# Two paired attention stages get an instruction order of their own on each engine, and the expanded keys move from GpSimd to ScalarE

**Trace summary.** One profiled execution on the slowest core, in us unless ns is written; L12 is line 12 of the kernel. 1 busy time (PEld: TensorE's weight loads), 2 busy tenths in 40 slices (PEclk: granted clock), 3 DMA queues, 4 the chain that ended last, 5 costly groups with the idle time before them and its releaser, 6 DMA issues.

```text
span 274.9 us, 5843 instructions
## 1 busy us (share of the span) xinstructions
PE 239.8 (87%) x2348; PEld 212.6 (77%) x2348; DVE 142.2 (52%) x377; ACT 88.1 (32%) x242; POOL 94.8 (34%) x99
## 2 busy tenths in 40 slices
PE   8988988999898999699899979988999999999520
PEld 8886877889696888598799979877888988885200
DVE  0166935658735766734747685363486342222105
ACT  0838742314533014522532132203323323332100
POOL 5035001294011397021266122216556655522110
PEclk9999999799999999999999999999999999999955
DMA  7703995006001006000000000253999499920126
GB/s 270 290 2 114 364 407 212 0 0 228 4 2 26 0 0 231 0 2 26 1 0 2 1 2 2 66 167 103 356 371 381 115 303 362 399 93 29 32 56 240
DMA packets 13379, 36.15 MB, mean 131 GB/s; under 512 B 1924, under 2 KB 6100, under 8 KB 13092
## 3 DMA queue, kind: packets, MB, share of 16 engines
q1 hardware_dynamic: 10420, 30.82, 31.1%
q0 software_dynamic: 1776, 3.25, 3.7%
q10 hardware_dynamic: 1152, 1.65, 1.7%
HBM read 32.13 MB, written 3.59 MB: 130 GB/s over the span
## 4 chain that ended last, share of the span: by engine, by line
PE 56%; DVE 15%; issue 12%; POOL 9%; ACT 4%; DMA 3%; POOLq 0%; DVEq 0%; ACTq 0%
PE banks L1483 8%; PE banks L1550 6%; PE banks L1361 4%; PE banks L1677 4%; PE banks L1500 3%; POOL parts L679 3%; PE banks L1709 3%; PE banks L1671 3%; PE banks L1570 2%; PE banks L1340 2%; PE banks L1351 2%; PE banks L1440 2%; POOL experts L619 2%; PE banks L1383 2%; PE banks L1471 2%
## 5 line engine op out<-in xcount | busy, mean ns | idle before, releaser
L679 POOL DMA_INDIRECT parts<-front,entry_rows x18 | 19.4, 1075 | 33.1 <-DVE front L1290 32.8
L1483 PE MATMUL banks<-experts,front 96*96 96x208 f32 x160 | 30.1, 347 | 0.6 <-DVE experts L1064 0.6
L1483 PEld LDWEIGHTS banks<-experts,front 96*96 96x96 f32 x160 | 26.8, 168 | 3.2 <-DVE experts L1064 1.0
L1064 DVE TENSOR_TENSOR experts<-banks,constants 96x416 f32<-96x416 f32 x40 | 21.4, 580 | 11.3 <-PE banks L1483 5.9
L619 POOL TENSOR_TENSOR experts<-experts 96x416 f32<-96x416 f32 x20 | 22.4, 1127 | 13.3 <-DVE experts L1064 13.3
L574 POOL TENSOR_TENSOR rstd_a<-variance_a,constants 128x2 f32<-128x2 f32 (+1 forms) x8 | 6.9, 859 | 54.7 <-DVE variance_a L950 36.3
L1677 PE MATMUL banks<-probs_by_key,experts 128*128 128x112 f32 x192 | 25.5, 283 | 0.0
L1677 PEld LDWEIGHTS banks<-probs_by_key,experts 128*128 128x128 f32 x192 | 22.6, 192 | 1.7
L1351 PE MATMUL banks<-constants 128*128 128x96 f32 x188 | 23.4, 277 | 0.0
L1351 PEld LDWEIGHTS banks<-constants 128*128 128x128 f32 x188 | 22.1, 192 | 0.4 <-issue 0.2
L673 POOL DMA_INDIRECT front<-moe_in,entry_rows x19 | 18.1, 951 | 11.6 <-issue 5.3
(11 more groups left out here) (211 smaller groups left out, 443.1 us busy)
## 6 DMA issues: line engine op xcount, KB each, us to landing
experts<-wgu SPq DMA_DIRECT2D x16, 576.0 KB, 7.7
experts<-wgu SPq DMA_DIRECT2D x6, 768.0 KB, 6.3
experts<-wdn SPq DMA_DIRECT2D x16, 288.0 KB, 6.6
patches<-xp SPq DMA_DIRECT2D x6, 384.0 KB, 5.3
experts<-wdn SPq DMA_DIRECT2D x1, 2304.0 KB, 13.1
front<-fw SPq DMA_DIRECT2D x1, 1840.0 KB, 7.0
front<-fw SPq DMA_DIRECT2D x1, 776.0 KB, 8.9
attended<-xp SPq DMA_DIRECT2D x2, 384.0 KB, 7.3
```

Of the source, the lines that this page charges most:

```text
L679: pool.indirect_dma_start(parts, bass.IndirectOffsetOnAxis(ent_rows[rows_of(j), 1, j:j + 1], 0), xy[rows_of(j), j * D:j * D + D], None).th ...
L1064: last = dve.tensor_tensor(w.tmp[:, n % 2, m], eo, turn[:, m].unsqueeze(2).to_broadcast([C, 2, GI, S]), ALU.mult)
L1483: last = mm(w.ps[(2, 3, 0)[n % 3]][0:C, CT * e:CT * e + CT], wqk2[:, k, (n + 4) % 5, e, :], real(w.fTb, k), start=(k == 0), stop=(k == 1))
```

**Old kernel.**

| what | value |
|---|---|
| time, median of 3 runs | 278.55 us |
| the profiled execution's own time | 276.76 us |
| its span in the trace | 274.9 us |
| busy: TensorE, VectorE, GpSimd, ScalarE | 239.8, 142.2, 94.8, 88.1 us |
| first paired stage, 48.48 to 89.07 us | 40.59 us, TensorE busy 37.35 |
| second paired stage, 89.07 to 132.24 us | 43.17 us, TensorE busy 38.05 |
| B(2), B(3) and routing, 132.24 to 190.00 us | 57.76 us, TensorE busy 54.11 |
| experts and the final sum, 190.00 to 274.90 us | 84.90 us, TensorE busy 67.81 |

**Task.**

```python
h = h + attention1(layernorm(h))                # A: 12 heads of 16, causal, biases on q, k, v and the projection
z = layernorm(h)
u = rms_norm(z) * norm1_w
x2 = z + attention2(rope(u))                    # B: 12 query heads, 3 key/value heads of 64, causal
moe_in = rms_norm(x2) * norm2_w
h = h + x2 + moe(moe_in)                        # 16 experts, the best 2 of each token, hidden width 384
```

**Patch.** Each engine gets an explicit order for the two paired stages in place of the common alternation.

- TensorE does the turns (transposes) of A(g+2) before B(g)'s last query product, A's score products right behind B's (they stood behind the transposes of B's probabilities), and the turns of B(g+1) behind A's attention products. `keep_busy` shrinks from 14 to 8 matmuls in b4(1), from 7 to 0 in b7(0) and b7(1), and from 10 to 0 in b1(2). b1(3) now stands behind b2(2).
- VectorE runs A's first normalisation after B's first rope product, A's row maxima between B's subtraction and B's row sums, A's subtraction after B's probabilities, A's division inside b6 and the copy of B's logits inside A's statistics. `choose(0)` moves from before to after b2(2).
- ScalarE writes B's expanded keys (`keys`, which B(2) and B(3) already used); GpSimd's two multiplications go.
- B's turned rows for the router get a buffer of their own, so that the next group's turned rows don't overwrite them.

The diff, cut to its core:

```diff
-PHASES, A_FIRST = 8, 3
-LEAD = (("A", 0), ("B", 0), ("B", 1))
-FOLLOW = (("A", 1), ("A", 2), ("A", 3))
+PHASES = 8
...
         zeros = sb("zeros", [128, D])
+        routed = sb("rows_to_route", [128, 2 * GT * 128])
...
             w.fTb = carve(2 * GT * 128, C)
+            w.fTr = routed[0:C, :] if s else w.fTb
             w.qr_all = carve(2 * R * CT).rearrange("p (e i r q) -> p e i r q", e=2, i=GI, r=R)
...
-        def stages(a_phases, b_phases):
-            phases = {"A": a_phases, "B": b_phases}
-            for (stage, g), (other, other_g) in zip(LEAD, FOLLOW):
-                order = [(n, what) for n in range(1, PHASES + 1) for what in ((stage, g), (other, other_g))]
-                for n in range(1, PHASES + 1):
-                    at = 2 * n - 2
-                    if stage == "B" and n == A_FIRST:
-                        order[at], order[at + 1] = order[at + 1], order[at]
-                    if stage == "A" and n == A_FIRST:
-                        order[at - 1], order[at] = order[at], order[at - 1]
-                for n, (what, group) in order:
-                    phases[what][n - 1](group)
+        def lead(phases):
+            order = [(n, g) for n in range(PHASES) for g in range(2)]
+            order[3], order[4] = order[4], order[3]
+            for n, g in order:
+                phases[n](g)
...
             def b2(g):
...
                 for n in range(5):
+                    if n == 1 and g < 2:
+                        a1(g + 2)
                     pool.wait_ge(rope_mul, g * 5 + (n + 1))
...
                     pool.tensor_tensor(to, w.tmp[:, n % 2, :, 0], w.tmp[:, n % 2, :, 1], ALU.add).then_inc(rope_add, 1)
-                    if n == 0 and g < 2:
-                        pool.wait_ge(rope_add, g * 5 + 1)
-                        for e in range(2):
-                            last = pool.tensor_tensor(
-                                w.kbd2[:, e], w.kr[:, e].unsqueeze(2).to_broadcast([C, GI, G, S]),
-                                const("group_of_row", C).unsqueeze(1).unsqueeze(3).to_broadcast([C, GI, G, S]),
-                                ALU.mult)
-                        last.then_inc(kbd2_ready, 1)
...
-            stages([a1, a2, a3, a4, nothing, nothing, nothing, a8],
-                   [b1, b2, nothing, nothing, nothing, b6, nothing, nothing])
-            for phase in (b1, b2):
-                phase(2)
-                phase(3)
+            lead([a1, a2, a3, a4, nothing, nothing, nothing, a8])
+            for g in range(2):
+                b2(g)
+                a2(g + 2)
+                a3(g + 2)
+                a4(g + 2)
+                b6(g)
+                a8(g + 2)
+            b2(2)
+            b1(3)
+            b2(3)
...
             def b7(g):
...
                 act.wait_ge(mt_done, g + 1)
-                act.activation(w.fTb, w.ps[1][0:C, :], ACT.Copy).then_inc(mt_ready, 1)
+                act.activation(w.fTr, w.ps[1][0:C, :], ACT.Copy).then_inc(mt_ready, 1)
...
-            stages([nothing, a2, a3, a4, a5, nothing, a7, nothing], [b1, b2, b3, b4, b5, b6, b7, nothing])
-            b1(2)
+            lead([nothing, a2, a3, a4, a5, nothing, a7, nothing])
+            b1(0)
+            for g in range(2):
+                b2(g)
+                keys(g)
+                a2(g + 2)
+                a3(g + 2)
+                b3(g)
+                b4(g)
+                a4(g + 2)
+                b5(g)
+                a5(g + 2)
+                b6(g)
+                b1(g + 1)
+                a7(g + 2)
+                b7(g)
+            b2(2)
+            b1(3)
+            keys(2)
             gate_exp(0)
-            b1(3)
-            b2(2)
-            keys(2)
+            b2(3)
             copy_ranks()
-            b2(3)
             keys(3)
...
         def _(dve):
-            def layer_stats(g, n, src, ready):
+            def layer_stats(g, n, src, ready, meanwhile=nothing):
                 for t in range(GT):
...
                 last.then_inc(ve_ready[n], 1)
+                meanwhile(g - 2)
                 dve.wait_ge(rs_ready[n], g + 1)
...
-            def softmax(g, n, w, rows):
-                s3 = w.s3
-                banks = [w.ps[(1 if n == 0 else 0) + t][0:rows, 0:12 * S].rearrange("p (h k) -> p h k", h=12)
-                         for t in range(GT)]
+            def logits_of(n, w, rows):
+                return [w.ps[(1 if n == 0 else 0) + t][0:rows, 0:12 * S].rearrange("p (h k) -> p h k", h=12)
+                        for t in range(GT)]
+            def row_max(g, n, w, rows):
                 for t in range(GT):
                     dve.wait_ge(s_done[n], g * GT + (t + 1))
-                    dve.tensor_reduce(mx[w.s][0:rows, 12 * t:12 * t + 12], banks[t], AX.X, ALU.max)\
+                    dve.tensor_reduce(mx[w.s][0:rows, 12 * t:12 * t + 12], logits_of(n, w, rows)[t], AX.X, ALU.max)\
                        .then_inc(max_ready[n], 1)
+            def less_max(g, n, w, rows):
                 for t in range(GT):
                     dve.wait_ge(max_ready[n], g * GT + (t + 1))
-                    last = dve.tensor_tensor(s3[:, 12 * t:12 * t + 12, :], banks[t],
+                    last = dve.tensor_tensor(w.s3[:, 12 * t:12 * t + 12, :], logits_of(n, w, rows)[t],
                                              mx[w.s][0:rows, 12 * t:12 * t + 12].unsqueeze(2).to_broadcast([rows, 12, S]),
...
                 last.then_inc(sub_ready[n], 1)
+            def softmax(g, n, w, rows):
+                row_max(g, n, w, rows)
+                less_max(g, n, w, rows)
...
                                   ALU.add).then_inc(h1_ready, 1)
-                layer_stats(g, 1, w.hB, h1_ready)
+                layer_stats(g, 1, w.hB, h1_ready, b8 if g >= 2 else nothing)
                 if g >= 2:
...
             def b2(g):
...
                 for n in range(5):
+                    if n == 1 and g < 2:
+                        a1(g + 2)
                     dve.wait_ge(eo_done, g * 5 + (n + 1))
...
             def b3(g):
                 softmax(g, 1, B[g], 104)
+                row_max(g + 2, 0, A[g + 2], 128)
                 weigh(g)
+                less_max(g + 2, 0, A[g + 2], 128)
...
                 dve.tensor_scalar(ve[1][:, :], ms[:, :], 1.0 / D, RMS_EPS, ALU.mult, ALU.add).then_inc(ve_ready[3], 1)
+                if g < 2:
+                    a6(g + 2)
                 dve.wait_ge(rs_ready[3], g + 1)
...
-            stages([a1, nothing, a3, a4, a5, a6, nothing, a8], [nothing, b2, b3, b4, b5, b6, nothing, b8])
+            lead([a1, nothing, a3, a4, a5, a6, nothing, a8])
+            for g in range(2):
+                b2(g)
+                a3(g + 2)
+                b3(g)
+                b4(g)
+                b5(g)
+                a5(g + 2)
+                b6(g)
+                a8(g + 2)
+            b2(2)
             choose(0)
-            b2(2)
             b2(3)
...
             def b1(g):
                 w = B[g]
-                keep_busy(w.ps[0], (9, 0, 10, 0)[g])
+                if g == 0:
+                    keep_busy(w.ps[0], 9)
+                elif g < 3:
+                    pe.wait_ge(x2_ready, g * 2)
                 pe.wait_ge(u_ready[0], g + 1)
...
                         pe.wait_ge(rope_mul, g * 5 + (n - 2))
+                    if g < 2 and n == 4:
+                        a2(g + 2)
+                    if g == 3 and n == 4:
+                        ranks(0)
                     for e in range(2):
...
                 else:
-                    keep_busy(w.ps[3], (0, 14, 4, 0)[g])
+                    keep_busy(w.ps[3], (0, 8, 4, 0)[g])
                 pe.wait_ge(p2_ready, g + 1)
...
             def b7(g):
                 w = B[g]
-                keep_busy(w.ps[1], (7, 7, 0, 8)[g])
+                keep_busy(w.ps[1], (0, 0, 0, 8)[g])
                 turned(w.ps[1], w.u, lambda t: (u_ready[1], g * GT + t + 1)).then_inc(mt_done, 1)
...
                     for k in range(2):
-                        last = mm(w.ps[2][:, E * t:E * t + E], w.fTb[:, 256 * k + 128 * t:256 * k + 128 * t + 128],
+                        last = mm(w.ps[2][:, E * t:E * t + E], w.fTr[:, 256 * k + 128 * t:256 * k + 128 * t + 128],
                                   wr[:, k, :], start=(k == 0), stop=(k == 1))
...
-            stages([a1, a2, a3, a4, a5, a6, a7, a8], [b1, b2, b3, b4, b5, b6, b7, b8])
-            b1(2)
+            lead([a1, a2, a3, a4, a5, a6, a7, a8])
+            b1(0)
+            for g in range(2):
+                b2(g)
+                a3(g + 2)
+                b3(g)
+                a4(g + 2)
+                b4(g)
+                b5(g)
+                a5(g + 2)
+                b6(g)
+                a6(g + 2)
+                b1(g + 1)
+                a7(g + 2)
+                b7(g)
+                a8(g + 2)
+                b8(g)
+            b2(2)
             b1(3)
-            b2(2)
-            ranks(0)
             b2(3)
...
             b3(3)
```

**After the run.** The edit saved 3.5% of the run time.

| | before | after |
|---|---|---|
| median | 278.16 us (277.65 to 279.08, 4 runs) | 268.1 us (267.5 to 270.53, 4 runs) |
| ratio to before, 95% interval | | 0.9652 (0.9609 to 0.9696) |
| span of the profiled execution | 274.9 us | 265.6 us |
| TensorE busy, share of the span | 239.8 us, 87% | 232.0 us, 87% |

A forecast was written before the change was run, and what follows sets the result against it. It took in-order TensorE's fillers and open waits in the paired stages as the slack: about 8 us off the second, 3 off the first, 1.5 back, making 9.5, taken as 8. Predicted 270.5 us, range 266.5 to 275.0.

The forecast's parts named there:

- rope chain: Second paired stage: the chain, lengthened by 2.41 us of key expansion on GpSimd, no longer makes TensorE wait; about 1.3 us.
- The second stage, forecast at 8 us: Second paired stage, 43.17 us before: savings less the copy of B's probabilities sum to about 8 us.
- the 30.7 us of needed work: Second paired stage on TensorE: about 30.7 us of its 43.17 us is needed work, the rest filler and idle.
- A's scores under B's softmax: Second stage: A's scores run under B's softmax in place of six fillers, saving about 1.3 us.
- A's earlier exponential: Second stage: A's exponential is ready earlier, saving 1.1 us of a 1.21 us idle.
- the open copy of B's probabilities: Second stage, before b5: B's probabilities must be copied with nothing left between, costing about 0.6 us.
- 1.1 + 4 us: Second stage: needed turns replace 1.80 us of filler (1.1); 2.37 us filler, 1.12 us wait and moved turns go (4).
- The wait of 1.12 us: Second stage, at the end of the 2.37 us filler: goes because B(2)'s turns are already done; within the 4 us.
- The first stage, forecast at 3 us: First paired stage: patch products stand where the second has fillers, so about 3 us gained, 1 us the wait at its end.
- What was given back, forecast at 1.5 us: Behind the stages: b1(3) and its copy now stand open in front of b2(3), costing 1.5 us.
- the cut for new waits: Whole kernel: 8 us taken in place of 9.5 us, since new waits appear in a tighter order.
- The way to the other side: Both stages: VectorE becomes the limit and TensorE without fillers gets a lower clock; about 281 us; slower by over 0.5% 0.06.

**Why the prediction was right.**

The forecast was 270.5 us (266.5 to 275.0), and the kernel took 268.1 us.

**The main cause.** What went is the time in which TensorE waited for VectorE and ScalarE, or covered such a wait with matmuls that nobody reads. Idle and filler together fell from 5.0 to 1.8 us in the first paired stage (3.24 + 1.80 to 1.82 + 0) and from 12.6 to 5.1 us in the second (5.12 + 7.48 to 3.09 + 2.02). TensorE's needed work hardly changed: without fillers and without what a lower clock added, it is 33.8 us in both kernels in the first stage, and 30.6 and 29.8 us in the second, out of which the turns of B(3), 0.64 us, moved behind it. The new order puts products of the other attention, or of the next group, into the waits, and only then can the fillers go. Two runs separate this. The old order with the new, smaller filler counts took 279.4 and 280.1 us, against 278.1 us of before: there the fillers only turned into waits (1.06 us became 2.40, 1.12 became 3.32). The new order with the old counts took 272.24 us, 2.3% under before. The order, with the keys on ScalarE as part of it, brings 6 us by itself, and taking out the fillers, which cover few waits by then, 3.3 us more.

**The keys.** The order needs that move. With the new order and the new filler counts, but the two multiplications that expand the keys back on GpSimd, right behind A's reciprocal root, the kernel took 274.99 us, only 1.7% under before and 1.8% above the changed kernel. The forecast counted the move as one part of a rope chain worth 1.3 us in the second stage, because it took 2.41 us off GpSimd. The run showed another reason, which the forecast didn't have: VectorE's normalisation beside the multiplications took 2.48 us in place of 0.67, and TensorE waited 1.81 us longer in each stage. Whether the move would have gained anything in the old order was not run.

**Which moves carry it.** Of the three reorderings that were undone one at a time, turning the next group's rows inside the stage, and not at its end, is the largest: without it the kernel was 1.1% (3.2 us) slower than the changed one, with waits of 0.65 and 1.01 us back in each stage. With A's scores and maxima put back behind B's transposes the stages were 0.56 and 2.46 us longer, part of it a lower clock, and with A's first turns put back the first was 1.03 us longer. The times resolve neither of these two, only the traces do. The effects overlap and don't add up, and the other moves on VectorE were not undone by themselves.

**The second stage, forecast at 8 us** (its terms add up to 8.2, and the 30.7 us of needed work to 30.6). It measured 6.72 us, and 8.2 without the 1.5 us that a stretch of granted clock at 0.50 cost there in the profiled execution. By parts of the stage:

- From the value products to the start of B's scores: 15.60 us before, 14.66 after, 0.9 us less. The forecast had 1.3 us for the rope chain, so this term was over-sized: one wait of 1.07 us before A's first turns stands in place of three of 0.61 + 0.68 + 0.39 us. The chain of waits leads to it through VectorE's first normalisation of A, which now lies between two of B's rope products.
- From the end of that part to A's transposes: 11.50 us before, 9.58 after, 1.9 us less. The forecast had 1.3 us for A's scores under B's softmax and 1.1 us for A's earlier exponential, less 0.6 us for the open copy of B's probabilities: 1.8 us. The wait of 1.21 us for the exponential is gone, and the new one for the copy is 0.56 us.
- From A's transposes to the end of A's attention products: 6.15 us before, 7.71 after. The lower clock accounts for 1.5 of these 1.6 us of loss, and the forecast did not have it in this sum.
- From there to the next value products: 9.92 us before (122.32 to 132.24 us), 4.50 after (116.81 to 121.31 us), 5.4 us less, the largest part. The forecast had 1.1 + 4 us for it. The early turns of B(2) make the two fillers of 1.80 and 2.37 us needless. The wait of 1.12 us, which the forecast put down to them too, stood before the turns of B(3) and went because these moved behind the stage; it is part of what was given back.

**The first stage, forecast at 3 us.** It measured 4.97 us. 1.7 us of that is the clock, which in the profiled execution of before fell in this stage; 3.3 are left. The wait of 1.01 us at its end, for the copy of the next group's turns, is gone as forecast.

**What was given back, forecast at 1.5 us.** The turns and their copy now standing before the last group's products cost 1.63 us, read as the growth of the stretch behind the stages. In the trace of after the turns start 1.62 us ahead of the products, 1.01 us of it a wait for the copy.

**What was luck.** The terms before the cut for new waits came to 9.5 us, and the spans differ by 9.3. Each stage by itself was off by more (4.97 against 3, 6.72 against 8): the clock fell in the first stage in before and in the second in after, which moved 1.7 and 1.5 us and nearly cancels in the sum. The cut to 8 us was for new waits, of which 0.38 us in each stage came, before B's turns for the router.

**The way to the other side.** The forecast named VectorE as the new limit and a lower clock without fillers, at 281 us. Neither decided the time: VectorE still ends the waits of 1.07, 1.00 and 0.38 us in the second stage, but it is busy 24.1 of the stage's 36.45 us, and the mean granted clock is 0.968 as before. But a long wait can bring the lower clock. Where the fillers went without the order, a 3.32 us wait was followed by a clock of 0.50, and that kernel was no faster than before.

TensorE's busy share would have told nothing: it is 87% in both kernels, since fillers count as busy. The Trainium skill says in "Perfetto Trace Analysis", Identifying the Most-Contended Engine, that matmul busy share is not a good measure of how close a kernel is to the roofline; its reason is pipelining, and these traces add fillers as a second one.

**What to carry to other kernels.**

Count filler matmuls as waits, not as work: what an in-order TensorE can win in a stage by reordering is at most idle plus filler, and it is won by moving an independent product into the wait first and taking the filler out second. The best candidates are operations whose inputs have been ready for long, such as the next group's transposes; they may need a buffer of their own, as the router's rows did here. When each engine has its own order, check which operations of VectorE and GpSimd on SBUF then fall side by side.

**What the hardware showed that was not expected.**

VectorE's pair of 128x192 normalisations took 0.67 us alone and 2.48 us beside two GpSimd multiplications of together 2.42 us, in both paired stages, and each of the two ended about 0.1 us behind a GpSimd one (in the second stage 97.44 and 98.64 us against 97.32 and 98.52). Two rope products of VectorE, which read PSUM, took 1.08 us beside the same multiplications in the kernel before, and 1.08 us without them. The Trainium skill states in "SBUF — State Buffer", section SBUF: two separate sides, that VectorE and GpSimd share a pair of ports: when VectorE's instruction is in a two-port mode, or has two SBUF inputs while GpSimd's reads SBUF, the one that starts first holds the pair for its whole instruction, and the other blocks. The coincidence of the ends, and the rope products with one input from PSUM, agree with that in kind; no run here shows the port, or the mode of the normalisation.

The kernel after still has such a meeting. The first half of B's last scaling on VectorE runs beside GpSimd's residual sum of 1.00 us and takes 1104 and 1101 ns in the two stages; the second half, with GpSimd done, takes 404 and 406 ns. The instructions of that line in the kernel after (minimum, median and maximum in ns, first and last start in us):

```profile
L1125 DVE SCALAR_TENSOR_TENSOR experts<-experts,rstd_b,front x8: 404/754/1148, 80.9 to 166.0; 128x192 f32<-128x192 f32 x8
```

TensorE waits 0.38 us for the scaling in each stage. Moving the sum was not tried.

The fall of TensorE's granted clock to 0.50 came behind two waits close together, 0.45 and 1.01 us in before and 1.00 and 0.56 us in after, as well as behind single ones of 2.40 to 3.32 us in the experiments. None of the shorter ones brings it about each time. The kernel after has the same 0.45 and 1.01 us ahead of its first stage and was granted 1.00 there; with A's first turns late the 1.01 and 0.56 us of the second stage passed at 1.00; and a wait of 2.40 us before B's transposes was followed by 0.50 with A's scores put back, and by 1.00 in the old order with fewer fillers. What decides it stays open here. In before and after the fall costs 1.7 and 1.5 us of the stage where it comes, which has to be taken out before stages of two traces are compared.
